# Mixtures of experts written out over 16 units, output products in halves, and key products one step earlier, in a fused two-layer kernel

## The chip, the cores and the metric

The kernel runs on one core of one Trainium2 chip. The metric is the device time of one execution in microseconds (us). A core has a matrix engine (TensorE, PE in the profile, with its weight loads as PEld), a vector engine (VectorE, DVE), an activation engine (ScalarE, ACT), a general engine (GpSimd, POOL) and an engine that issues transfers (SyncE, SP). Each runs its own list of instructions and waits on semaphores for the others. TensorE writes to PSUM, which is used here as eight banks of 128 x 512 floats, numbered 0 to 7.

## The reference: what is computed

A batch of 16 x 64 = 1024 tokens of width 128 goes through two layers of three blocks each; every block is added to its input. Cut to what matters here:

```python
# layer 0
x = x + cross_attention(layernorm(x), ctx)       # ctx: 16 x 1601 x 128, one head
x = x + causal_self_attention(layernorm(x))      # 16 heads
x = x + mixture0(layernorm(x))
# layer 1
x = x + transformer(layernorm(x), ctx, mask)     # cross-attention, 16 heads, 1601 keys;
                                                 # self-attention; feed-forward; a layernorm after each
x = x + quantised_attention(layernorm(x))
x = x + mixture1(layernorm(x))

def mixture0(x):                                 # 8 experts, 2 of them per token
    tok_w = weights_of_the_top_2(x @ gate)       # tokens x 8, zero elsewhere
    g, u = x @ w1[e], x @ w3[e]                  # 128 -> 512, for every expert e
    return sum over e of (silu(g) * u) @ w2[e] * tok_w[:, e]

def mixture1(x):                                 # the same with relu(x @ W1[e] + b1[e]),
    ...                                          # no second product, and b2[e] on the output
```

## The kernel before

**The mixtures** (`e0` in layer 0, `e1` in layer 1) compute every expert for every token. The work comes in 16 units: one expert `e` times one half `t` of the tokens (512). A unit has four first products `h0` to `h3`, one for each 128 of the 512 inner columns, and one output product `y`. A first product multiplies in split precision: weights and tokens are held as a high and a low part (`QS` holds the weights' parts, `QB` the tokens'), and three matmuls of 128x512 are added up, so 6 matmuls a step in `e0` (w1 and w3) and 3 in `e1`. `y` is 16 matmuls of 128x128, from the gated inner values (`hidT`, named `PT` or `work_area` in the rows, by turns from unit to unit) and `w2` (named `expert_area`); a row of the trace counts two for each of these, so 32.

The units run in loops of four rounds; a round is two experts (`j`) times two halves (`t`). TensorE, ScalarE, VectorE and GpSimd have such a loop each; in `e1` the first round is written out and three are looped; SyncE loops over three rounds of loads, since the first two experts are loaded ahead. All matmuls are recorded at line 270, in a helper. In a round the steps stand in the order of `EXPERT_STEPS`:

```python
for n in range(len(JT)):
    EXPERT_STEPS += [("h", n, 0), ("h", n, 1)] + ([("y", n - 1, None)] if n else []) + [("h", n, 2), ("h", n, 3)]
EXPERT_STEPS.append(("y", len(JT) - 1, None))
```

So inside a round the output product of a unit stands in the middle of the next unit's first products, and that of the round's fourth unit stands directly behind its own `h3`. Around the steps:

- In `e0` step `c` writes banks 2(c%2) and 2(c%2)+1; ScalarE takes silu of the first (line 651) and VectorE multiplies it with the second into `hidT` (line 667), the gating. A first product waits for the gating of two steps before. In `e1` step `c` writes bank 2(c%2), and ScalarE adds the bias and takes relu (line 654); a first product waits for that pass of two steps before.
- `y` of half `t` writes one bank, 4+t. Behind it VectorE adds its four quarters, each multiplied by the expert's column of weights, to `x` (four instructions at line 672, each linked by a wait to the one before).
- That column is read from `wcol`, into which VectorE copies two columns of `tok_w` at the head of each round (line 660, two copies), behind the fourth unit's additions of the round before. The first first-product of a round waits for the second copy.
- Weights lie in two buffers (`j`). Expert e+2 may be loaded into the buffer of e when the output product of e's second half is done: SyncE waits for it and issues three transfers (line 588), GpSimd waits for them and makes the parts (lines 573 and 575, in pairs; two pairs in `e0`, one in `e1`), and the first product of expert e+2 waits for the last part.
- Before `e0` and `e1` VectorE routes: the last step makes `tok_w` (line 541). VectorE also splits the tokens, ahead of routing.

**The cross-attention of layer 1** runs over 16 slots, one batch each, and a slot is 13 steps; in step k TensorE does the scores of 128 keys and the value products of earlier ones for the current batch. Beside them it prepares the next batch: 26 matmuls that give maxima (`m0` to `m25`, read by VectorE at line 1601; in the rows `PS<-KS,QM`), which the table `UNITS` gives to steps and banks (0, 1 or 7); and the items of the table `SIDE`, one per step, in bank 7: value products `v0` to `v3` and key products `k0` to `k3` (in the rows `ctxT,w_L_xattn_ck_w`). A key product is copied by ScalarE (`prT`), split by GpSimd into `kh` and `kl` (lines 1046 and 1048), and sent by SyncE's transfers into `KS`, stacked as the maxima need them. `IN_BANK7` is the order in which the items use bank 7. The loop over slots covers ten of them; the others are written out.

## Time and profile before

| what | value |
|---|---|
| time, median of 3 runs | 1298.47 us (1297.81 to 1303.3) |
| the profiled execution: its time / its span | 1301.03 us / 1299.2 us |
| PE busy | 1044.6 us, 80% of the span |
| PEld busy | 767.6 us, 59% |
| DVE / ACT / POOL busy | 664.2 / 498.5 / 345.9 us (51%, 38%, 27%) |
| share of PE in the chain that ended last | 47%, of it 42 points at line 270 |

The span runs from the first to the last instruction of the profiled execution; all places in the rows below are microseconds from its start. Busy times are sums over the whole span, over stages that have different limits: an engine with 80% may be full in one stage and wait in another. The granted clock (PEclk) is the share of full speed that TensorE was given. The first mixture lies at about 217 to 393 us, the cross-attention of layer 1 at about 430 to 910, the second mixture from about 1170 to the end.

### The profile page before, as it was taken

What the parts mean: (1) busy time and instruction counts of PE and PEld (TensorE: products, weight loads), DVE (VectorE), ACT (ScalarE), POOL (GpSimd) and SP (SyncE); (2) the same over time, 40 slices, a digit from 0 to 9 for tenths busy, and PEclk for the clock granted to TensorE, in tenths of its full rate; (3) what the DMA queues carried; (4) which work ended last, traced back from release to release, by engine and by line L of the source; (5) the groups of instructions that cost most, each with busy time, mean ns of one, the idle gap of its engine ahead of it and who ended that gap; (6) DMA issues with size and microseconds to landing.
All of it is one profiled execution on the core that took longest, in us unless ns stands there. A gap on an engine that the chain in (4) does not pass through costs nothing.

```text
span 1299.2 us, 24638 instructions
## 1 busy us (share of the span) xinstructions
PE 1044.6 (80%) x9486; PEld 767.6 (59%) x9486; DVE 664.2 (51%) x1318; ACT 498.5 (38%) x657; POOL 345.9 (27%) x360
## 2 busy tenths in 40 slices
PE   5998674998892799999999999999767524748888
PEld 3676453877771366666666666666535312537777
DVE  3445656343343555566666666666175477663111
ACT  1442261222221155555655555555524102302333
POOL 1100303112202534444444444444140013020110
PEclk9998885999997789999999999999987867759999
DMA  7584010010202444444444444433000000101110
GB/s 243 176 309 195 1 49 0 25 48 24 99 0 48 105 110 118 102 111 111 117 110 110 110 110 104 111 97 79 2 1 2 0 0 1 33 0 34 33 32 16
DMA packets 54241, 96.81 MB, mean 75 GB/s; under 512 B 15704, under 2 KB 31856, under 8 KB 54176
## 3 DMA queue, kind: packets, MB, share of 16 engines
q1 hardware_dynamic: 54176, 95.90, 26.8%
q8 instruction: 46, 0.75, 0.2%
q14 instruction: 19, 0.16, 0.0%
HBM read 40.97 MB, written 13.84 MB: 42 GB/s over the span
## 4 chain that ended last, share of the span: by engine, by line
PE 47%; issue 19%; DVE 12%; POOL 12%; ACT 4%; DMA 2%; SPq 2%; POOLq 0%; DVEq 0%; ACTq 0%
PE PS L270 42%; POOL kl L1048 4%; POOL kh L1046 3%; PE PS L1222 2%; DVE u_all L283 2%; DMA KS<-kl 2%; POOL QB L1031 1%; PE PS L362 1%; PE PS L300 1%; POOL rstd_all L289 1%; PE PS L1255 1%; DVE x L672 1%; SPq L890 1%; ACT work_area L412 1%; DVE stats_all L275 1%
## 5 line engine op out<-in xcount | busy, mean ns | idle before, releaser
L1601 DVE TENSOR_REDUCE mx<-PS 128x1 f32<-128x512 f32 (+2 forms) x416 | 257.2, 666 | 183.4 <-PE PS L270 182.4
L1185 ACT ACTIVATE PT<-PS 128x1024 f32<-128x1024 f32 (+1 forms) x208 | 210.6, 1021 | 64.4 <-PE PS L270 63.0
L270 PE MATMUL PS<-QB,QS 128*128 128x512 f32 x576 | 162.6, 431 | 23.1 <-DVE wcol L660 21.7
L270 PE MATMUL PS<-QB,KS 128*128 128x256 f32 (+1 forms) x832 | 162.4, 321 | 0.4 <-DMA QB<-nml 0.3
L270 PE MATMUL PS<-KS,QM 128*128 128x512 f32 (+1 forms) x512 | 145.6, 385 | 21.1 <-DMA KS<-kl 19.8
L270 PEld LDWEIGHTS PS<-QB,QS 128*128 128x128 f32 x576 | 111.1, 204 | 62.3 <-issue 26.7
L270 PEld LDWEIGHTS PS<-QB,KS 128*128 128x128 f32 (+1 forms) x832 | 116.2, 188 | 36.5 <-issue 25.0
L672 DVE SCALAR_TENSOR_TENSOR x<-PS,wcol,x 128x128 f32<-128x128 f32 x128 | 44.9, 351 | 139.6 <-PE PS L270 136.2
L270 PEld LDWEIGHTS PS<-KS,QM 128*128 128x128 f32 x512 | 80.1, 194 | 42.1 <-issue 30.1
L270 PEld LDWEIGHTS PS<-expert_area,work_area 128*128 128x128 f32 (+2 forms) x1000 | 79.1, 174 | 25.9 <-ACT work_area L415 12.3
L270 PE MATMUL PS<-expert_area,work_area 128*128 128x128 f32 (+3 forms) x1000 | 82.4, 258 | 12.9 <-DVE work_area L667 5.9
L300 PE MATMUL PS<-consts,u_all 128*128 128x128 f32 x64 | 15.6, 426 | 90.5 <-DVE u_all L283 69.9
L651 ACT ACTIVATE work_area<-PS 128x512 f32<-128x512 f32 x64 | 38.3, 599 | 128.8 <-PE PS L270 128.8
L573 POOL TENSOR_TENSOR QS<-expert_area,consts 128x512 fp32r<-128x512 f32 x24 | 25.0, 1041 | 219.5 <-DMA expert_area<-in_L_ffn_experts_w 123.1
L1046 POOL TENSOR_TENSOR kh<-prT,consts 128x512 fp32r<-128x512 f32 x32 | 33.6, 1051 | 168.6 <-ACT prT L1163 168.6
L270 PE MATMUL PS<-ctxT,w_L_xattn_ck_w 128*128 128x512 f32 (+1 forms) x128 | 63.0, 575 | 15.8 <-ACT prT L1163 12.4
L270 PE MATMUL PS<-PT,work_area 128*32 128x128 f32 (+1 forms) x1664 | 67.5, 280 | 2.7 <-ACT PT L1185 2.7
L270 PE MATMUL PS<-PT,early 128*32 128x128 f32 (+1 forms) x1664 | 67.0, 279 | 2.3 <-ACT PT L1185 2.3
L300 PEld LDWEIGHTS PS<-consts,u_all 128*128 128x128 f32 x64 | 12.6, 224 | 92.2 <-DVE u_all L283 52.5
L270 PE MATMUL PS<-w_L_xattn_cv_w,ctxT 128*128 128x128 f32 (+1 forms) x416 | 64.2, 294 | 0.4 <-ACT work_area L1152 0.4
L270 PEld LDWEIGHTS PS<-expert_area,PT 128*128 128x128 f32 x512 | 59.6, 192 | 1.5
L270 PE MATMUL PS<-expert_area,PT 128*128 128x128 f32 x512 | 59.8, 275 | 0.0
(254 smaller groups left out, 1534.4 us busy)
## 6 DMA issues: line engine op xcount, KB each, us to landing
KS<-kh SPq DMA_DIRECT2D x128, 128.0 KB, 2.4
ctxT<-context_transposed SPq DMA_DIRECT2D x16, 800.5 KB, 4.3
context_transposed<-transposed SPq DMA_DIRECT2D x14, 800.5 KB, 10.2
KS<-kh SPq DMA_DIRECT2D x128, 72.1 KB, 2.1
KS<-kl SPq DMA_DIRECT2D x64, 128.0 KB, 2.4
context<-in_ctx SPq DMA_DIRECT2D x8, 768.0 KB
expert_area<-in_L_ffn_experts_w SPq DMA_DIRECT2D x24, 256.0 KB, 3.0
KS<-kl SPq DMA_DIRECT2D x64, 72.1 KB, 2.1
```

The source lines that it names most:

```text
L270: return T.matmul(o, l, r, start=start, stop=stop, **k)
L275: V.bn_stats(stats_all[:, t, :], src[:, t, :]).then_inc(ln_stats, 1)
L283: V.tensor_scalar(dst[:, t, :], src[:, t, :], mv_all[:, t, 0:1], rstd_all[:, t:t + 1], ALU.subtract, ALU.mult).then_inc(ln_xn, 1)
L300: last = T.transpose(PS[:, 512 * (6 + h) + 128 * t:512 * (6 + h) + 128 * t + 128], src[:, 4 * h + t, :], ident)
L573: P[name + "_g"].done(G.tensor_tensor(hi, w[:, j, :], one.broadcast_to([128, FF]), ALU.mult), f"w{2 * k + 1}hi{j}")
L651: ins = S.activation(g_act[:, c % 2, :], bank(2 * (c % 2)), ACT.Silu)
L672: last = V.scalar_tensor_tensor(x[:, 4 * t + q, :], PS[:, 512 * (4 + t) + q * 128:512 * (4 + t) + (q + 1) * 128], wcol[:, j, 4 * t + q:4 * ...
L1046: P["keys_g"].done(G.tensor_tensor(kh[:, c0:c0 + cw], src, one.broadcast_to([128, cw]), ALU.mult), f"kh{m}")
L1048: P["keys_g"].done(G.tensor_tensor(kl[:, c0:c0 + cw], src, kh[:, c0:c0 + cw], ALU.subtract), f"kl{m}")
L1185: P["exp_a"].done(S.activation(PT[0:rows, par, :], PS[0:rows, 1024 + 1024 * par:2048 + 1024 * par], ACT.Exp), f"e{k}")
L1222: last = T.transpose(PS[:, 512 * (4 + g % 2) + 128 * j:512 * (4 + g % 2) + 128 * j + rows], ctx_nat[n % 4][0:rows, b, k0 + j, :], consts[0 ...
L1601: P["max_v"].done(V.reduce_max(mx[:, p:p + len(parts), c:c + 1], bank(bk, cw * len(parts)).rearrange("q (p k) -> q p k", k=cw), AX), f"m{m}")
```

## The change

The loops over rounds go: `e0` and `e1` are written out over 16 units on all engines, and weights, waits and transfers name their expert directly. With them go `wcol`, its copies and the wait for them; the additions read `tok_w` by its column. `y` is cut into two halves, 8 matmuls each, one behind `h1` and one behind `h3` of the next unit, so that every unit but the last has the same order: h0 h1 y(n-1, first half) h2 h3 y(n-1, second half). The halves write banks 4+t and 6+t. In `e1` the four first products of a unit have a bank each (0 to 3), and a first product waits for ScalarE's pass of the same step of the unit before. The additions are two behind each half, unlinked, with a new semaphore `_q` that counts the first one of each pair. In the cross-attention the third maximum that uses bank 7 moves from step 6 to step 8, and `k0` and `k1` from steps 7 and 8 to steps 6 and 7.

The diff, cut:

```diff
-        wcol = sb("wcol", [128, 2, PAIRS])
...
-        JT = [(j, t) for j in range(2) for t in range(2)]
+        UNITS_ET = [(e, t) for e in range(EXPERTS) for t in range(2)]
...
-        for n in range(len(JT)):
-            EXPERT_STEPS += [("h", n, 0), ("h", n, 1)] + ([("y", n - 1, None)] if n else []) + [("h", n, 2), ("h", n, 3)]
-        EXPERT_STEPS.append(("y", len(JT) - 1, None))
+        for n in range(len(UNITS_ET)):
+            before = [[("y", n - 1, h)] if n else [] for h in range(2)]
+            EXPERT_STEPS += [("h", n, 0), ("h", n, 1)] + before[0] + [("h", n, 2), ("h", n, 3)] + before[1]
+        EXPERT_STEPS += [("y", len(UNITS_ET) - 1, h) for h in range(2)]
...
-            for j in range(2):
-                G.wait_ge(P[name + "_w"][j], 48 * i + 48)
+            for e in range(EXPERTS):
+                j = e % 2
+                G.wait_ge(P[name + "_w"][j], 48 * (e // 2 + 1))
...
-            for j in range(2):
-                moe_load(name, srcs, j, j)
-            with sp.Fori(0, EXPERTS // 2 - 1) as i:
-                for j in range(2):
-                    at(sp, name + "_p", f"y{j}1", i)
-                    moe_load(name, srcs, 2 * i + 2 + j, j)
+            for e in range(EXPERTS):
+                if e >= 2:
+                    at(sp, name + "_p", f"y{e - 2}11")
+                moe_load(name, srcs, e, e % 2)
...
-                    if c >= 2:
-                        at(T, used, step_name("h", n, c - 2), i)
+                    if not gated:
+                        if n:
+                            at(T, used, step_name("h", n - 1, c))
+                    elif c >= 2:
+                        at(T, used, step_name("h", n, c - 2))
                     elif n:
-                        at(T, used, step_name("h", n - 1, c + 2), i)
-                    elif c == 0 and not isinstance(i, int):
-
-                        at(T, name + "_v", "w1", i)
+                        at(T, used, step_name("h", n - 1, c + 2))
...
-                        o = bank(2 * (c % 2) + k)
+                        o = bank(2 * (c % 2) + k if gated else c)
...
-                at(T, used, step_name("h", n, 3), i)
...
+                at(T, used, step_name("h", n, 3))
                 if n >= 2:
-                    at(T, name + "_v", step_name("y", n - 2, None), i)
-                for q in range(4):
...
+                    at(T, name + "_v", step_name("y", n - 2, c))
...
+                for q in (2 * c, 2 * c + 1):
+                    for f in CH:
+                        last = mm(bank(4 + t + 2 * c)[:, 128 * (q % 2):128 * (q % 2) + 128],
+                                  hidT[n % 2][:, f, q * 128:(q + 1) * 128], w2[:, j, f, :], start=f == 0, stop=f == FC - 1)
...
-            for j in range(2):
-                vdone(V.tensor_copy(wcol[:, j, :].unsqueeze(2), tok_w[:, :, bass.ds(2 * i + j, 1)]), name + "_v", f"w{j}", i)
...
-                for q in range(4):
+                if n >= 2:
+                    V.wait_ge(P[name + "_q"], 2 * (n - 2) + c + 1)
+                    at(V, name + "_v", step_name("y", n - 2, c))
+                for q in (2 * c, 2 * c + 1):
                     last = V.scalar_tensor_tensor(x[:, 4 * t + q, :],
...
-                                                  wcol[:, j, 4 * t + q:4 * t + q + 1], x[:, 4 * t + q, :],
+                                                  tok_w[:, 4 * t + q, e:e + 1], x[:, 4 * t + q, :],
                                                   ALU.mult, ALU.add)
-                    if q < 3:
-                        link(last)
...
+                    if q % 2 == 0:
+                        last.then_inc(P[name + "_q"], 1)
...
-                         (6, (0, 1, 7)), (7, (0, 1)), (8, (0, 1)), (9, (0, 1, 7)), (10, (0,))):
+                         (6, (0, 1)), (7, (0, 1)), (8, (0, 1, 7)), (9, (0, 1, 7)), (10, (0,))):
...
-        SIDE = {1: "sum", 2: "v0", 3: "v1", 4: "v2", 5: "v3", 7: "k0", 8: "k1", 11: "k2", 12: "k3"}
-        IN_BANK7 = ["m4", "sum", "v0", "v1", "v2", "v3", "m17", "k0", "k1", "m24", "nm", "k2", "k3"]
+        SIDE = {1: "sum", 2: "v0", 3: "v1", 4: "v2", 5: "v3", 6: "k0", 7: "k1", 11: "k2", 12: "k3"}
+        IN_BANK7 = ["m4", "sum", "v0", "v1", "v2", "v3", "k0", "k1", "m21", "m24", "nm", "k2", "k3"]
...
-            with pe.Fori(0, EXPERTS // 2) as i:
-                moe_tensor("e0", True, i)
+            moe_tensor("e0", True)
```

TensorE in `e0`, before: the round's end, from the third unit's output product (`expert_area,PT`) over the fourth unit's `h2` and `h3` (`QB,QS`) and its output product (`expert_area,work_area`) to the loop's branch.

```order
L270 MATMUL PS<-expert_area,PT 128x128 x16
L229 REGISTER_ALU
L270 MATMUL PS<-QB,QS 128x512 x6
L229 REGISTER_ALU
L270 MATMUL PS<-QB,QS 128x512 x6
L229 REGISTER_ALU x2
L270 MATMUL PS<-expert_area,work_area 128x128 x16
L1311 REGISTER_ALU
L1311 COMPARE_AND_BRANCH
```

And after, from the first unit on: its four first products with the second unit's `h0` and `h1` (36 matmuls), then half an output product, two first products, half an output product, and so on.

```order
L261 MATMUL PS<-QB,QS 128x512 x36
L261 MATMUL PS<-expert_area,PT 128x128 x8
L261 MATMUL PS<-QB,QS 128x512 x12
L261 MATMUL PS<-expert_area,PT 128x128 x8
L261 MATMUL PS<-QB,QS 128x512 x12
L261 MATMUL PS<-expert_area,work_area 128x128 x8
L261 MATMUL PS<-QB,QS 128x512 x12
```

Between any two pieces of outputs there are now two first products, at what were the round's edges too; no branch is left.

VectorE in `e0`, before, at a round's head: the copies of two columns of `tok_w`, and the first gating behind them.

```order
L660 COPY wcol<-tok_w 128x8
L229 ISA
L660 ISA [waits e0_v]
L660 COPY wcol<-tok_w 128x8
L229 REGISTER_ALU
L229 ISA [waits e0_v]
L667 TENSOR_TENSOR PT<-work_area,PS 128x512 [waits e0_a]
```

After, from the last step of routing on:

```order
L532 TENSOR_TENSOR tok_w<-tok_w,hot 128x64 [waits dve_link]
L656 TENSOR_TENSOR PT<-work_area,PS 128x512 [waits e0_a,r0_v]
L656 TENSOR_TENSOR PT<-work_area,PS 128x512 [waits e0_a] x3
L656 TENSOR_TENSOR work_area<-work_area,PS 128x512 [waits e0_a] x2
L664 SCALAR_TENSOR_TENSOR x<-PS,tok_w,x 128x128 [waits e0_p]
L664 SCALAR_TENSOR_TENSOR x<-PS,tok_w,x 128x128
```

The copies are gone and the gating follows the routing; the additions come in pairs, the first pair after six gatings.

TensorE in a slot of the cross-attention, before, steps 6 to 8: scores (`QB,KS`), value products (`PT,work_area`), maxima (`KS,QM`) and the key products (`w_L_xattn_ck_w`) `k0` and `k1`.

```order
L270 MATMUL PS<-QB,KS 128x256 x4
L270 MATMUL PS<-KS,QM 128x512 x3
L270 MATMUL PS<-PT,work_area 32x128 x8
L270 MATMUL PS<-QB,KS 128x256 x4
L270 MATMUL PS<-KS,QM 128x512 x2
L270 MATMUL PS<-PT,work_area 32x128 x8
L270 MATMUL PS<-ctxT,w_L_xattn_ck_w 128x512
L270 MATMUL PS<-QB,KS 128x256 x4
L270 MATMUL PS<-KS,QM 128x512 x2
L270 MATMUL PS<-PT,work_area 32x128 x8
L270 MATMUL PS<-ctxT,w_L_xattn_ck_w 128x512
```

And after, the same steps:

```order
L261 MATMUL PS<-QB,KS 128x256 x4
L261 MATMUL PS<-KS,QM 128x512 x2
L261 MATMUL PS<-PT,work_area 32x128 x8
L261 MATMUL PS<-ctxT,w_L_xattn_ck_w 128x512
L261 MATMUL PS<-QB,KS 128x256 x4
L261 MATMUL PS<-KS,QM 128x512 x2
L261 MATMUL PS<-PT,work_area 32x128 x8
L261 MATMUL PS<-ctxT,w_L_xattn_ck_w 128x512
L261 MATMUL PS<-QB,KS 128x256 x4
L261 MATMUL PS<-KS,QM 128x512 x3
L261 MATMUL PS<-PT,work_area 32x128 x8
```

Each key product stands one step further up, and the step with three maxima is now the one behind them.

## Rows read from the trace of the kernel before

**Rows 1.** Busy time by stretch: us, PE, PEld, DVE, ACT, POOL, PEclk, DMA share, GB/s

```profile
262.40:306.60 44.20, 39.80 (x224) 32.97 (x225) 16.97 (x34) 10.87 (x17) 9.19 (x8) 0.96 0.11 36
647.00:708.00 61.00, 58.47 (x660) 41.22 (x659) 37.05 (x63) 35.52 (x46) 28.21 (x37) 1.00 0.44 110
```

**Rows 2.** Timeline, PE in `e0`: start, us, operation, [idle before <-what ended it]

```profile
255.86 3.83 PE L270 MATMUL PS<-expert_area,work_area 128*128 128x128 f32 x32 [1.48 <-DVE work_area L667]
262.46 10.76 PE L270 MATMUL PS<-QB,QS 128*128 128x512 f32 x36 [2.76 <-DVE wcol L660]
...
286.06 6.11 PE L270 MATMUL PS<-QB,QS 128*128 128x512 f32 x24
292.01 3.73 PE L270 MATMUL PS<-expert_area,PT 128*128 128x128 f32 x32
295.50 3.04 PE L270 MATMUL PS<-QB,QS 128*128 128x512 f32 x12
```

**Rows 3.** Timeline, DVE in `e0`

```profile
216.62 0.22 DVE L541 TENSOR_TENSOR tok_w<-tok_w,hot 128x64 f32<-128x64 f32 x1
...
259.74 1.51 DVE L672 SCALAR_TENSOR_TENSOR x<-PS,wcol,x 128x128 f32<-128x128 f32 x4 [4.00 <-PE PS L270]
261.84 0.49 DVE L660 COPY wcol<-tok_w 128x8 f32 x2 [0.59 <-DVE x L672]
...
391.88 1.51 DVE L672 SCALAR_TENSOR_TENSOR x<-PS,wcol,x 128x128 f32<-128x128 f32 x4 [4.00 <-PE PS L270]
```

**Rows 4.** Timeline, PE: a pair of first products in `e0`, and in `e1`

```profile
241.89 3.05 PE L270 MATMUL PS<-QB,QS 128*128 128x512 f32 x12
...
1192.33 1.64 PE L270 MATMUL PS<-QB,QS 128*128 128x512 f32 x6
```

**Rows 5.** Timeline, SP's queue and POOL in `e0`: weight loads and splits

```profile
242.34 1.39 SPq L588 DMA_DIRECT2D expert_area<-in_L_ffn_experts_w  x3
...
249.97 1.27 POOL L575 TENSOR_TENSOR QS<-expert_area,QS 128x512 fp32r<-128x512 f32 x1
...
294.55 1.27 POOL L575 TENSOR_TENSOR QS<-expert_area,QS 128x512 fp32r<-128x512 f32 x1
```

**Rows 6.** Timeline, PE and DVE in `e1`

```profile
1175.29 3.84 PE L270 MATMUL PS<-expert_area,PT 128*128 128x128 f32 x32
...
1185.60 3.40 PE L270 MATMUL PS<-QB,QS 128*128 128x512 f32 x12
1188.84 3.73 PE L270 MATMUL PS<-expert_area,PT 128*128 128x128 f32 x32
...
1194.74 3.84 PE L270 MATMUL PS<-expert_area,work_area 128*128 128x128 f32 x32 [0.78 <-ACT work_area L654]
1201.06 6.36 PE L270 MATMUL PS<-QB,QS 128*128 128x512 f32 x18 [2.48 <-DVE wcol L660]
...
1217.53 3.40 PE L270 MATMUL PS<-QB,QS 128*128 128x512 f32 x12
...
1295.02 1.51 DVE L672 SCALAR_TENSOR_TENSOR x<-PS,wcol,x 128x128 f32<-128x128 f32 x4 [4.57 <-PE PS L270]
```

**Rows 7.** Timeline, SP's queue and POOL in `e1`: weight loads and splits

```profile
1187.06 1.18 SPq L588 DMA_DIRECT2D b<-in_L_ffn_b  x1
...
1193.02 1.28 POOL L575 TENSOR_TENSOR QS<-expert_area,QS 128x512 fp32r<-128x512 f32 x1
...
1222.96 1.27 POOL L575 TENSOR_TENSOR QS<-expert_area,QS 128x512 fp32r<-128x512 f32 x1
```

**Rows 8.** Timeline, PE and POOL in a slot of the cross-attention

```profile
796.21 0.73 PE L270 MATMUL PS<-KS,QM 128*128 128x512 f32 x2 [0.87 <-DMA KS<-kl]
...
826.37 0.73 PE L270 MATMUL PS<-KS,QM 128*128 128x512 f32 x2 [0.71 <-DMA KS<-kl]
...
820.94 1.29 POOL L1048 TENSOR_TENSOR kl<-keys_f,kh 128x512 fp32r<-128x512 f32 x1
```

**Rows 9.** Waits of all engines: who <- what: us in total, times, longest

```profile
PE PS L270 <- DMA KS<-kl: 19.8, 16, 4.4
```

More of the change, by code:

```diff
@@ L632, in moe_tensor, with moe_scalar @@
                     continue
-                at(T, used, step_name("h", n, 3), i)
-                if n == 0 and isinstance(i, int):
-                    at(T, name + "_v", "w1", i)
+                at(T, used, step_name("h", n, 3))
                 if n >= 2:
-                    at(T, name + "_v", step_name("y", n - 2, None), i)
-                for q in range(4):
-                    for c in CH:
-                        last = mm(PS[:, 512 * (4 + t) + q * 128:512 * (4 + t) + (q + 1) * 128],
-                                  hidT[n % 2][:, c, q * 128:(q + 1) * 128], w2[:, j, c, :], start=c == 0, stop=c == FC - 1)
-                P[name + "_p"].done(last, step_name("y", n, None))
-        def moe_scalar(name, gated, i, beside={}):
+                    at(T, name + "_v", step_name("y", n - 2, c))
+                elif (name, n, c) == ("e1", 0, 1):
+                    at(T, "r1_v", "end")
+                for q in (2 * c, 2 * c + 1):
+                    for f in CH:
+                        last = mm(bank(4 + t + 2 * c)[:, 128 * (q % 2):128 * (q % 2) + 128],
+                                  hidT[n % 2][:, f, q * 128:(q + 1) * 128], w2[:, j, f, :], start=f == 0, stop=f == FC - 1)
+                P[name + "_p"].done(last, step_name("y", n, c))
+        def moe_scalar(name, gated, beside={}):
             for kind, n, c in EXPERT_STEPS:
@@ L1019, in _ @@
             ln_all_gpsimd(2)
-            with g.Fori(0, EXPERTS // 2) as i:
-                moe_gpsimd("e0", True, i)
-            g.wait_ge(P["e0_v"].sem, 4 * P["e0_v"].n)
+            moe_gpsimd("e0", True)
+            g.wait_ge(P["e0_v"].sem, P["e0_v"].n)
             G.memset(VA[0], 1.0).then_inc(consts_ready, 1)
@@ L1093, in _ @@
             ln_all_gpsimd(8)
-            with g.Fori(0, EXPERTS // 2) as i:
-                moe_gpsimd("e1", False, i)
+            moe_gpsimd("e1", False)
         @block.scalar
@@ L1137, in _ @@
             route_scalar("r0")
-            with act.Fori(0, EXPERTS // 2) as i:
-                moe_scalar("e0", True, i)
-            act.wait_ge(P["e0_v"].sem, EXPERTS // 2 * P["e0_v"].n)
+            moe_scalar("e0", True)
+            act.wait_ge(P["e0_v"].sem, P["e0_v"].n)
             S.activation(QS[:, :, :].rearrange("p g t -> p (g t)"), consts[:, C_QROW:C_QROW + 1].broadcast_to([128, 4 * TOKENS]),
@@ L1198, in _ @@
             attn_scalar("a2", scale=unit[:, 0:1])
-            moe_scalar("e1", False, 0, {(0, 1): lambda: route_scalar("r1")})
-            with act.Fori(0, EXPERTS // 2 - 1) as i:
-                moe_scalar("e1", False, i + 1)
+            moe_scalar("e1", False, {(0, 1): lambda: route_scalar("r1")})
         @block.tensor
```

80 lines of the change are left out of this document (36 added, 44 removed).

## The prediction

> **What bounds the kernel now.** I read the busy time by stretches first. In a round of the first mixture TensorE works 39.80 of 44.20 us, at a mean granted clock of 0.96; VectorE, ScalarE and GpSimd work 17, 11 and 9. In the stretch of the layer-1 cross-attention it works 58.47 of 61.00 at 1.00 [rows 1]. So TensorE sets the time in both stages, and what can be won is its idle time and the slow matmuls that follow it. Next I read its own rows, where a bracket gives the idle time ahead of a row and what ended it.
>
> In the first mixture a unit in the middle of a round takes 9.44 us (286.06 to 295.50), 5.95 of first products and 3.49 of output matmuls [rows 2]. At a round's end two holes follow each other. The last output block (255.86) waits 1.48 for the last gating, since nothing stands between the products and the outputs that need them. The next round's first product (262.46) waits 2.76 for `wcol`, the copy of the gate columns at line 660. That copy is queued on VectorE behind the four additions of the last unit (259.74, 1.51 long) and the loop's edge, 0.59 idle (261.84) [rows 3]. After that hole the 36 matmuls of a round's opening take 10.76 us [rows 2]; three times twelve at the pace of the unbroken row, 2.90 each (below), plus the 0.6 of waits that they hold, would be 9.3. So a hole costs about 1.5 more in slow matmuls.
>
> The second mixture has the same edge, 0.78 and 2.48 [rows 6]. In the cross-attention the idle time that comes back in nearly every slot (one batch's pass of 13 steps) is the wait of maximum m0 for stacked keys: 16 waits, 19.8 us in total, the longest 4.4 [rows 9]; two of them are 796.21 and 826.37, one slot apart [rows 8].
>
> **The change, part by part: first mixture (e0).** First the pace. Twelve first products end 3.05 us after they start, six end after 1.64 [rows 4]; the difference over six is 0.235 each. With about 0.08 more for the first one behind an output block, a group of twelve costs 2.90, one of six 1.49. An output block costs 3.49; it already holds 0.08 of overlap with what follows, which two half blocks hold twice, so 3.41. A unit is then 2 x 2.90 + 3.41 = 9.2 (9.3 without that overlap), if TensorE never waits.
>
> Does it wait? Product h2 needs the gating of h0. Now half an output block, 1.7, and h1, 1.45, stand between them. The latency it must cover is what the round's end bares: 1.48 with nothing between [rows 2]. So the short waits inside a round (9.44 against 9.2) go, and so does the 1.48 at the edge, since y(n-1) now has the next unit's h0 and h1, and the earlier unit's second half, ahead of it. The `wcol` copies and their wait go: `tok_w` is read by its column. The three inner holes with their slow openings go with them.
>
> The opening: the products no longer wait for `wcol`, so h(0,0) and h(0,1) run while VectorE still routes. Their gating cannot start before VectorE has finished `tok_w` at 216.84 [rows 3]; with 0.7 for the gating, h(0,2) starts at about 217.6. Left from there: 2.9 (rest of unit 0), 15 x 9.2 = 138.0, the last output block 3.5, and two additions after it with their latency 1.0 (before: four linked ones, 1.51). For slow matmuls at the opening I add 1.5, the price of a hole (bounds 0 and 3).
>
> What is late next is the **load of expert e+2**. It may start when the last output matmul of expert e is done, and in the new order one unit, 9.2 us, lies between that and its first use; in the loop the holes lay there as well. The chain is: SyncE's three issues (242.34, 1.39), landing, four splits on GpSimd. From 241.89, where that output block ends, to the end of the last split, 251.24, it is 9.35; for the next even load, 286.06 to 295.82, it is 9.76 [rows 2, 4, 5]. So each of six loads holds TensorE for 0.2 to 0.6, with its own wake-up up to 1.0: I take 0.5, 3.0 together (bounds 0 and 6).
> End of e0: 217.6 + 2.9 + 138.0 + 3.5 + 1.0 + 1.5 + 3.0 = 367.5, against 391.88 + 1.51 = 393.39 now [rows 3]: **25.9 gained** (22 to 30).
>
> **Second mixture (e1).** Up to the first output block (1175.29) the path runs over routing and the bias matmuls, which the change leaves; a faster h(0,0..3) only waits for `tok_w`. From there two edits act. The four banks let a product wait for the ScalarE pass of a whole unit earlier, not of two products earlier: six cost 1.49 instead of half of 3.24 (1185.60 to 1188.84, the 3.49 of the outputs taken off 6.73) [rows 4, 6]. A unit is 2 x 1.49 + 3.41 = 6.4. The order and the removed wait act as in e0. Sum: 1175.29 + 1.75 + 1.49 + 1.75 (half, two products, half) + 14 x 6.4 + 3.5 + 1.0 = 1274.4. The loads have only 6.4 to hide in. The usual chain is 6.7 (1217.53 to 1224.23), the first one 8.7 (1185.60 to 1194.30), whose last issue took 1.18 us [rows 6, 7]: 5 x 0.3 + 2.3 = 3.8 (bounds 1 and 7). End 1278.2 against 1295.02 + 1.51 = 1296.53 [rows 6]: **18.3 gained** (15 to 21).
>
> **Cross-attention.** Key products k0 and k1 move one step forward, in front of the maximum that shared bank 7; that one moves behind them, from step 6 to step 8. A slot is 30.16 long (796.21 to 826.37), a step 2.3; less the matmuls that change sides, k1 comes 2.0 earlier. With it moves the whole tail of the chain: ScalarE's copy, the split `kl` on GpSimd (820.94, 1.29 long), the DMAs into `KS`, whose landing ends m0's wait at 826.37 [rows 8]. GpSimd and SyncE are idle at that point, so nothing they had queued is in the way. The mean wait without the longest is (19.8 - 4.4) / 15 = 1.03 [rows 9], under 2.0, so nearly all go. The longest is in the first slot, where there are no maxima to move past: it stays. I leave 1 for the two next longest, up to 1 for the moved maximum, which now has k1's copy just ahead of it in its bank: **13.5 gained** (9 to 15).
>
> **Sum.** 25.9 + 18.3 + 13.5 = 57.7. The profiled execution took 1301.03 us, its span 1299.2; less 57.7 that is 1243.3. It lay 2.56 above the median of the runs, 1298.47, so the median should be 1298.47 - 57.7 = 1240.8, say 1241.
>
> **A page on this.** TensorE's clock is told by the rows: after a wait of 1.48 the output block takes 3.83, hardly longer than the 3.73 of others [rows 2], and with waits of 0.7 to 0.9 in every slot the cross-attention stays at 1.00, the level of 2.4 GHz [rows 1, 8]. After 2.76 of idle the matmuls are slow. The Trainium skill speaks against the four banks here: its page "TensorE: Matmul & The Clock Gate", section "A second HAM failure mode: psum-queue depth-cycling", says that a kernel which cycled through PSUM banks had many short idles between groups of matmuls, and its clock swung between the levels. The rows just named agree with no fall at such short waits, so by them the sum stands; by the page it would be the first rival.
>
> **Rivals.**
> (a) *The clock falls at every load wait.* Each of twelve waits then costs the price of a hole, 1.5 to 1.7: 20 us, 1261. For it: the waits come back every two units, on a regular beat. Against it: the 1.48 wait above did not do it. 0.07.
> (b) *The key move buys nothing:* m0's wait is replaced by one of the moved maximum for bank 7, or of the next for VectorE, which now has three maxima in each of two steps in a row. The two orders give VectorE the same matmuls by the end of the second step, so I hold it small. 1241 + 13.5 = 1254. 0.12.
> (c) *The load chain grows and sets the pace: slower.* Place: the first product of experts 2 to 7, in both mixtures. An expert's two units then take one unit plus the chain. To give back 57.7 and pass 0.5% (6.5 us) the chain must be 5.4 longer on each of twelve loads: 15 in e0, 12 in e1. Seen: at most 9.8 in e0's rows and 8.7 in e1's, where one issue stretched from some 0.4 to 1.18 [rows 7]. 1305 and more. 0.03. The Trainium skill's page "Runtime: NRT & Kernel Launch", section "Instruction fetch mechanics", says that a taken branch can stall the fetch while straight-line code is fetched ahead, mostly hidden; the stretched issue is at a loop's first pass, which agrees, and by that rule writing the loops out makes this rival less likely.
> (d) *The holes are filled by another wait,* for a reason that no row shows, and the mixtures take what they took: within 0.5%. 0.03.
>
> **How the numbers follow.** The forecast has 0.75: 1241, by itself 1233 to 1249 (the bounds above, not all on one side). For 8 in 10 the range reaches to (b): 1231 to 1254. About 0.5% is what a measurement of this kernel tells from no change; faster by more has the forecast, (a) and (b), 0.94; within it (d), 0.03; slower (c), 0.03.
>
> **What would show it.** In the changed profile: no TensorE idle time ended by a copy of gate columns; units of e0 9.2 to 9.3 apart and of e1 6.4, with a wait ahead of each expert's first product ended by GpSimd's second split, 0.2 to 1.0 in e0 and about 0.3 in e1; clock at 1.00 through both mixtures; slots some 0.9 shorter, with waits for `KS` left only in the first ones. I am wrong if units stay above 9.4 or 6.7, if an expert's wait is over 1.5, or if waits on bank 7 stand in the slots.

## The result and the profile after

The changed kernel takes 1237.25 us (median of 4 runs, 1233.52 to 1238.93), the kernel before in the same rounds 1298.64. The ratio is 0.9516, with a 95% interval of 0.9484 to 0.9548: 61 us less. The forecast was 1241, with 1231 to 1254 as its range.

Of the profile's page, the busy times of the engines (us, share of the span, instructions):

```profile
span 1236.8 us, 24084 instructions
...
PE 1021.8 (83%) x9486; PEld 766.7 (62%) x9486; DVE 656.6 (53%) x1302; ACT 494.4 (40%) x654; POOL 345.7 (28%) x360
```

The span fell by 62.4 and TensorE's busy time by only 22.8: most of the gain is idle time, the rest is matmuls that ran at the slow clock and no longer do, and short waits that the rows of before hold without a bracket. Busy time by stretch, in the columns of [rows 1]: the whole first mixture, a stretch of the cross-attention, the whole second mixture.

```profile
217.00:366.90 149.90, 146.32 (x886) 127.34 (x884) 63.52 (x128) 37.70 (x64) 27.59 (x24) 1.00 0.14 43
616.00:714.00 98.00, 96.88 (x1100) 69.26 (x1100) 62.15 (x103) 59.09 (x77) 44.76 (x60) 1.00 0.45 113
1128.20:1234.10 105.90, 103.67 (x716) 93.88 (x716) 21.95 (x66) 41.24 (x60) 13.84 (x12) 1.00 0.13 33
```

TensorE is busy for 98% of both mixtures, at a granted clock of 1.00. Its rows in the first mixture, which answer to [rows 2]:

```profile
212.00 5.47 PE L261 MATMUL PS<-QB,QS 128*128 128x512 f32 x12
217.77 6.15 PE L261 MATMUL PS<-QB,QS 128*128 128x512 f32 x24 [0.30 <-DVE PT L656]
...
237.51 1.95 PE L261 MATMUL PS<-expert_area,work_area 128*128 128x128 f32 x16
239.21 3.04 PE L261 MATMUL PS<-QB,QS 128*128 128x512 f32 x12
242.09 1.95 PE L261 MATMUL PS<-expert_area,PT 128*128 128x128 f32 x16
...
246.68 1.95 PE L261 MATMUL PS<-expert_area,PT 128*128 128x128 f32 x16
249.02 3.04 PE L261 MATMUL PS<-QB,QS 128*128 128x512 f32 x12 [0.39 <-POOL QS L569]
...
341.25 1.95 PE L261 MATMUL PS<-expert_area,PT 128*128 128x128 f32 x16
344.06 3.04 PE L261 MATMUL PS<-QB,QS 128*128 128x512 f32 x12 [0.87 <-POOL QS L569]
```

No row waits for gate columns. Half an output product and two first products follow each other every 4.58 (237.51 to 242.09), a unit every 9.17. What is left are six waits for the last split, ahead of an expert's first product. The bracket understates them: without a wait a half block is followed after 1.70 (237.51 to 239.21), here after 2.34 and 2.81. So the first wait costs 0.64 and not 0.39, the longest 1.11 and not 0.87. The six cost 4.0 by spacing. The split that the first of them waits for is this one, as in [rows 5]; it ends at 248.87:

```profile
247.60 1.27 POOL L569 TENSOR_TENSOR QS<-expert_area,QS 128x512 fp32r<-128x512 f32 x1
```

VectorE opens and closes the stage with these rows, which answer to [rows 3]:

```profile
216.77 0.22 DVE L532 TENSOR_TENSOR tok_w<-tok_w,hot 128x64 f32<-128x64 f32 x1
...
366.24 0.61 DVE L664 SCALAR_TENSOR_TENSOR x<-PS,tok_w,x 128x128 f32<-128x128 f32 x2 [1.18 <-PE PS L261]
```

TensorE in the second mixture, answering to [rows 6], with an expert's wait in it, and VectorE's last row:

```profile
1135.94 1.95 PE L261 MATMUL PS<-expert_area,PT 128*128 128x128 f32 x16
1137.64 1.64 PE L261 MATMUL PS<-QB,QS 128*128 128x512 f32 x6
1139.12 1.95 PE L261 MATMUL PS<-expert_area,work_area 128*128 128x128 f32 x16
...
1161.82 1.95 PE L261 MATMUL PS<-expert_area,PT 128*128 128x128 f32 x16
1164.72 1.64 PE L261 MATMUL PS<-QB,QS 128*128 128x512 f32 x6 [0.95 <-POOL QS L569]
```

```profile
1233.50 0.61 DVE L664 SCALAR_TENSOR_TENSOR x<-PS,tok_w,x 128x128 f32<-128x128 f32 x2 [1.18 <-PE PS L261]
```

A half step is 3.18, a unit 6.36. The wait at 1164.72, expert 3, is the longest of the stage (1.20 by spacing; all together 2.9). Ahead of it stands a stretched issue: two transfers of that expert took SyncE 1.75 us, the same two of every other expert that is loaded in this stage 0.82.

```profile
1157.43 1.75 SPq L582 DMA_DIRECT2D expert_area<-in_L_ffn_W  x2
```

In the cross-attention the row of the waits view that answers to [rows 9], and a slot's first maximum, which answers to [rows 8]; it follows the scores directly and has no bracket:

```profile
PE PS L261 <- DMA KS<-kl: 5.7, 3, 4.8
```

```profile
753.62 1.04 PE L261 MATMUL PS<-QB,KS 128*65 128x256 f32 x4
754.50 0.62 PE L261 MATMUL PS<-KS,QM 128*128 128x512 f32 x2
```

The stages of all profiles are in one table, worked out from rows: each mixture from the end of its routing (`tok_w`) to the end of its last addition, the cross-attention from the first maximum to the start of the last matmul of scores. The median of the kernel before was 1298.64 beside the changed one, and 1300.7, 1301.6 and 1302.2 in the three groups of runs below.

| kernel | e0 | cross-attention | e1 | median |
|---|---|---|---|---|
| before | 176.55 | 501.56 | 125.68 | 1298.64 |
| changed | 149.86 | 485.48 | 105.91 | 1237.25 |
| changed, once more | 149.79 | 484.28 | 107.46 | 1237.11 |
| keys_only | 176.52 | 480.91 | 124.49 | 1280.59 |
| keys_back | 148.87 | 496.52 | 108.61 | 1253.81 |
| keys_alone | 149.86 | 498.02 | 106.72 | 1250.93 |
| written_out | 171.58 | 505.05 | 124.57 | 1297.07 |
| no_copies | 158.14 | 500.26 | 114.75 | 1270.24 |
| whole_y | 151.47 | 485.58 | 104.13 | 1237.86 |
| two_banks | 150.17 | 481.51 | 108.10 | 1236.77 |
| round_edges | 147.53 | 485.58 | 104.67 | 1231.00 |
| load_dose | 179.21 | 485.13 | 107.49 | 1270.07 |
| early_load | 145.84 | 484.21 | 103.04 | 1229.31 |
| early_load, once more | 145.83 | 482.05 | 103.04 | 1229.92 |

In the five profiles whose first mixture has the code of the changed kernel, that stage takes 148.87 to 150.17, by its load waits. The cross-attention spreads over 480.9 to 485.6 with one step table and over 496.5 to 505.1 with the other; the second mixture spreads by up to 2.7 for the same code, by its load waits too. So a few microseconds are read from stages and rows, not from medians.

### The profile page after: what moved, and what is told of

Same layout as the page of the kernel before. It is cut to its first block, busy times and chain, and to the rows that moved or that the text cites. A ratio compares the mean times of both kernels' runs of the same rounds, so it can differ in the third digit from the quotient of the medians.

```text
span 1236.8 us, 24084 instructions
## 1 busy us (share of the span) xinstructions
PE 1021.8 (83%) x9486; PEld 766.7 (62%) x9486; DVE 656.6 (53%) x1302; ACT 494.4 (40%) x654; POOL 345.7 (28%) x360
## 4 chain that ended last, share of the span: by engine, by line
PE 66%; DVE 14%; POOL 6%; ACT 5%; DMA 4%; issue 3%; SPq 2%; POOLq 0%; DVEq 0%; ACTq 0%
PE PS L261 60%; PE PS L1212 2%; DMA expert_area<-in_L_ffn_experts_w 2%; DVE u_all L274 2%; PE PS L353 1%; POOL QS L569 1%; ACT PT L1177 1%; POOL QS L567 1%; PE PS L291 1%; POOL rstd_all L280 1%; ACT work_area L403 1%; PE PS L1245 1%; DVE stats_all L266 1%; DVE work_area L452 1%; DVE smax L451 1%
## 5 line engine op out<-in xcount | busy, mean ns | idle before, releaser
L261 PE MATMUL PS<-QB,QS 128*128 128x512 f32 x576 | 153.5, 411 | 4.4 <-POOL QS L569 4.0
L261 PEld LDWEIGHTS PS<-QB,QS 128*128 128x128 f32 x576 | 106.1, 193 | 28.8 <-issue 4.9
L261 PEld LDWEIGHTS PS<-KS,QM 128*128 128x128 f32 x512 | 80.7, 193 | 26.3 <-issue 13.5
L664 DVE SCALAR_TENSOR_TENSOR x<-PS,tok_w,x 128x128 f32<-128x128 f32 x128 | 39.0, 347 | 97.0 <-PE PS L261 97.0
L261 PE MATMUL PS<-expert_area,PT 128*128 128x128 f32 x512 | 62.4, 275 | 0.0
```

Source lines behind the costliest of these rows:

```text
L261: return T.matmul(o, l, r, start=start, stop=stop, **k)
L664: last = V.scalar_tensor_tensor(x[:, 4 * t + q, :], bank(4 + t + 2 * c)[:, 128 * (q % 2):128 * (q % 2) + 128], tok_w[:, 4 * t + q, e:e + 1 ...
```

## The experiments

**The three stages apart.** keys_only is the kernel before with the new step table, keys_back the changed kernel with the old one. The edit, one way or the other:

```diff
-                         (6, (0, 1, 7)), (7, (0, 1)), (8, (0, 1)), (9, (0, 1, 7)), (10, (0,))):
+                         (6, (0, 1)), (7, (0, 1)), (8, (0, 1, 7)), (9, (0, 1, 7)), (10, (0,))):
...
-        SIDE = {..., 7: "k0", 8: "k1", 11: "k2", 12: "k3"}
+        SIDE = {..., 6: "k0", 7: "k1", 11: "k2", 12: "k3"}
...
```

> The kernel before with nothing changed but the step table of the cross-attention: k0 and k1 in steps 6 and 7, the third maximum of bank 7 in step 8. Theory (the three stages add up, and the lead of the keys is what brings the slots their gain): the mixtures stay at 176.6 and 125.7 us, the cross-attention goes from 501.6 to about 485.4, as in the changed kernel, and the median falls by about 16, to 1282 to 1284. Rival (part of the slots' gain in the changed kernel comes from the earlier end of the first mixture, by transfers that start at another time): a fall of under 13.

> The changed kernel with the step table of before, so the two mixtures alone. Theory (they add up): the mixtures take 149.9 and 105.9 us as in the changed kernel, the cross-attention is back at about 501, the time is 1252 to 1255, about 45.5 below the kernel before. Rival: writing the loops out has cost something elsewhere, such as stretched issues of SyncE around the cross-attention, and the stages outside the mixtures are longer by 2 or more than in the kernel before.

The stages add up: each kernel has the stages of the parts it holds. The table is worth 20 us by the first pair (ratio 0.9858, interval 0.9832 to 0.9883), where some 16 were expected, the mixtures 47 by the second (0.9644, 0.9600 to 0.9688). In keys_back no stretch between the mixtures or behind them is more than 0.4 longer than before; the one ahead of the first mixture, whose code is the same in all kernels, is 1.06 longer, inside its spread (214.7 to 220.0 over all profiles). The two sum to 67 and not 61, mainly because the cross-attention is 4.6 shorter in keys_only than in the changed kernel and 5.0 shorter in keys_back than before. The last section says where most of the 4.6 lies.

**Did the maximum have to move?** keys_alone moves k0 and k1 and leaves the third maximum in step 6, ahead of k0 in bank 7.

> The changed kernel with the key products k0 and k1 in steps 6 and 7, but the third maximum left in step 6, ahead of k0 in bank 7. Theory (the maximum had to move for the keys to move): k0 then waits for VectorE to have read the last of three maxima that TensorE writes within 0.9 us; VectorE needs 0.67 for each, about 2.0 in a row, and only one block of value products (0.57) stands between, so TensorE waits 0.6 to 1.0 in each slot at k0; the cross-attention takes 495 to 501 us instead of 485.4, and nearly all of the gain of the keys is given back. Rival (the lead alone does it and the maximum is incidental): 485 to 488, no wait ahead of k0.

The theory held. The waits view, and the place in a slot:

```profile
PE PS L261 <- DVE mx L1586: 15.9, 18, 1.2
PE PS L261 <- DMA KS<-kl: 6.6, 3, 4.3
```

```profile
753.65 1.12 PE L261 MATMUL PS<-ctxT,w_L_xattn_ck_w 128*128 128x512 f32 x2 [1.01 <-DVE mx L1586]
```

The waits for keys are gone but for the first ones (6.6 in all; 5.7 in the changed kernel), and one of 1.01 for VectorE stands ahead of k0. The stage is back at 498.

**The mixtures step by step.** written_out is the kernel before with its loops written out and nothing else (`with pe.Fori(0, EXPERTS // 2) as i:` becomes `for i in range(EXPERTS // 2):`, on every engine). no_copies goes on from it:

```diff
-            for j in range(2):
-                vdone(V.tensor_copy(wcol[:, j, :].unsqueeze(2), tok_w[:, :, bass.ds(2 * i + j, 1)]), name + "_v", f"w{j}", i)
...
-                        at(T, name + "_v", "w1", i)
...
-                                                  wcol[:, j, 4 * t + q:4 * t + q + 1], x[:, 4 * t + q, :],
+                                                  tok_w[:, 4 * t + q, 2 * i + j:2 * i + j + 1], x[:, 4 * t + q, :],
```

> The kernel before with the loops over rounds of both mixtures written out on all engines, and nothing else: the copies of gate columns, the order, the undivided output products, the banks and the step table stay. Theory (the copy and the order make the edges, not the loop): at a round's edge the copies start some 0.4 us sooner behind the additions, since VectorE's branch (0.59 idle in the rows) goes; TensorE still waits about 2.3 for them and its matmuls behind the hole are still slow. First mixture 176.6 - 3 x 0.4 = 175, second 125.7 - 1 = 125, the time 1 to 3 us below before. Rival (the loop itself is the cost): the wait falls below 1.5, the clock stays, and the first mixture comes to 165 or less.

> The same with the copies gone as well: the additions read the gate table by its column and TensorE's wait for the copy is dropped; the order of before stays, with the undivided output product of a round's fourth unit directly behind its h3. Theory (most of the mixtures' gain is the copy's): first mixture as with undivided products in the changed kernel, 151.5, and three edges more at 1.48 + 0.25: 156.7. Second mixture, with two banks and undivided products, a unit of 6.73 and three edges at 0.78 + 0.25: 111.5 to 112.5. No load waits. The copy is then worth 18 to 19 us of the first mixture's 26.7 and 13 of the second's 19.8, and all that the changed kernel adds (halves, four banks, one order throughout) 7 and 6. Rival (the hole ahead of y is what makes the clock fall): 161 or more in the first mixture.

Two edges of the first mixture in written_out, and one in no_copies:

```profile
258.26 3.84 PE L270 MATMUL PS<-expert_area,work_area 128*128 128x128 f32 x32 [1.41 <-DVE work_area L667]
264.11 9.29 PE L270 MATMUL PS<-QB,QS 128*128 128x512 f32 x36 [2.02 <-DVE wcol L660]
...
306.08 10.75 PE L270 MATMUL PS<-QB,QS 128*128 128x512 f32 x36 [2.02 <-DVE wcol L660]
```

```profile
253.44 3.84 PE L270 MATMUL PS<-expert_area,work_area 128*128 128x128 f32 x32 [1.41 <-DVE work_area L662]
257.03 9.27 PE L270 MATMUL PS<-QB,QS 128*128 128x512 f32 x36
```

Without the loop the hole shrinks from 2.76 to 2.02 (0.55 of it is the gap of 0.59 ahead of VectorE's copies [rows 3], now 0.04), and in this execution two of three edges keep the clock: 9.29 and 9.30 for 36 matmuls at 264.11 and 349.51, 10.75 at 306.08 (the row 349.51 is like 264.11). Before, the same 36 took 10.76, 10.72 and 10.49. So the loop was worth 3 x 0.74 + 2 x 1.46 = 5.1 of the first mixture (5.0 measured), more than the 1.5 expected: a small cut in the hole took the clock's fall away with it. In the second mixture the stage is 1.1 shorter, which is no more than its spread: keys_only, with the loops, has 124.49. The time fell by 5 (0.9954, 0.9931 to 0.9977). The copies were worth 13.4 and 9.8 more, with the loop 18.4 and 10.9 (18 to 19 and 13 were expected); order, halves and banks bring the last 8.3 and 8.8. My 156.7 and 112 for no_copies were too low by 1.4 and 3: a unit is 9.5 there and not 9.44, and the second mixture's first output block ran slow (5.47, elsewhere 3.84).

**Are halves needed, are four banks needed?** whole_y puts both halves of an output product behind h1; two_banks gives the second mixture its two banks and its wait of two products before again.

```diff
-            EXPERT_STEPS += [("h", n, 0), ("h", n, 1)] + before[0] + [("h", n, 2), ("h", n, 3)] + before[1]
+            EXPERT_STEPS += [("h", n, 0), ("h", n, 1)] + before[0] + before[1] + [("h", n, 2), ("h", n, 3)]
```

```diff
-                    if not gated:
-                        if n:
-                            at(T, used, step_name("h", n - 1, c))
-                    elif c >= 2:
+                    if c >= 2:
...
-                        o = bank(2 * (c % 2) + k if gated else c)
+                        o = bank(2 * (c % 2) + k)
...
```

> The changed kernel with both halves of an output product behind h1 of the next unit, none behind h3: the loops stay written out, the banks and the additions stay as they are. Theory (the halves brought the short waits inside a round): in the first mixture h0 and h1 of a unit stand directly behind h2 and h3 of the last, so a unit is again about 9.44 instead of 9.17, 15 x 0.27 = 4 us on the stage (149.9 to 154). In the second mixture four banks leave a whole unit to ScalarE, so nothing changes there: 105.9. Rival (the halves are not needed once the edges are gone): 149.9 and 105.9.

> The changed kernel with the first products of the second mixture in banks 0 and 2 as before, each waiting for ScalarE's pass of two products before; the halves stay. My prediction put the fall of a unit from 6.73 to 6.4 down to the four banks: then a unit goes back to about 6.7 and the second mixture from 105.9 to about 111. Rival (the halves alone do it): half an output product, 1.7 us, and another first product, 0.75, now stand between any product and the pass it needs, which covers a pass of some 0.6 with its latency; then the unit stays at 6.36, the stage at 106, and the four banks bring nothing that the halves had not brought.

whole_y, TensorE in the first and in the second mixture:

```profile
236.20 3.73 PE L261 MATMUL PS<-expert_area,work_area 128*128 128x128 f32 x32
239.69 6.13 PE L261 MATMUL PS<-QB,QS 128*128 128x512 f32 x24
245.65 3.73 PE L261 MATMUL PS<-expert_area,PT 128*128 128x128 f32 x32
...
1147.88 3.73 PE L261 MATMUL PS<-expert_area,PT 128*128 128x128 f32 x32
1151.37 3.04 PE L261 MATMUL PS<-QB,QS 128*128 128x512 f32 x12
1154.25 3.73 PE L261 MATMUL PS<-expert_area,work_area 128*128 128x128 f32 x32
```

In the first mixture a unit is 9.45 again, 15 x 0.28 = 4.2 more, as expected. The last block, directly behind its h3, waits another 1.4. But the stage grew by only 1.6: no row waits for a split any more. The output product that releases a load is done in the middle of a unit and not at its end, so that 12.4 us (two first products and a unit) and not 9.2 lie between it and the first use. The halves won 4.2 inside and 1.4 at the end, and lost 4.0 to the loads. In the second mixture a unit is 6.37 and the load waits are gone too, so it is faster than the changed kernel. two_banks in the second mixture:

```profile
1160.87 1.95 PE L261 MATMUL PS<-expert_area,work_area 128*128 128x128 f32 x16
...
1164.05 1.95 PE L261 MATMUL PS<-expert_area,work_area 128*128 128x128 f32 x16
...
1213.92 1.64 PE L261 MATMUL PS<-QB,QS 128*128 128x512 f32 x6 [1.79 <-POOL QS L569]
```

The half step is 3.18 with two banks too. The stage is longer only by its load waits: 5.1 by spacing here, 2.9 in the changed kernel, and 103.0 is left in both. So either edit alone, halves or four banks, brings a unit to 6.4; the second of them adds nothing.

**The order at a round's edge.** round_edges puts both halves of every fourth unit's output directly behind its own h3, as before, with no copies.

```diff
-            before = [[("y", n - 1, h)] if n else [] for h in range(2)]
+            before = [[("y", n - 1, h)] if n % 4 else [] for h in range(2)]
...
+            if n % 4 == 3:
+                EXPERT_STEPS += [("y", n, h) for h in range(2)]
```

> The changed kernel, but after every fourth unit both halves of its output product stand directly behind its own h3, as at the end of a round before; the loops stay written out, and no copy of gate columns comes back. Theory (an edge has two holes, of which the order owns the first and the copy the second): in the first mixture TensorE waits 1.48 and some 0.25 of restart for the last gating at three inner edges, and no longer between y and the next h0; the clock does not fall at 1.5 us of idle; the stage is 149.9 + 3 x 1.7 = 155. In the second mixture the edge costs 0.78 + 0.25 each: 105.9 + 3.1 = 109. The load behind an edge starts no later than now, so its wait does not grow. Rival (the slow openings belong to the first hole): 3 x 1.5 more in the first mixture, 159 or above.

```profile
246.56 1.95 PE L261 MATMUL PS<-expert_area,PT 128*128 128x128 f32 x16
248.34 3.74 PE L261 MATMUL PS<-expert_area,work_area 128*128 128x128 f32 x32
251.83 9.21 PE L261 MATMUL PS<-QB,QS 128*128 128x512 f32 x36
```

Both theories fell. The output block (248.34) waits 0.08 and not 1.48: the second half of the earlier unit (246.56) stands between h3 and it, and that alone covers the gating. I had reckoned the edge of an undivided block. And the stage got faster than the changed kernel's, 147.53, since no load wait is left: at an edge an odd expert's output is done two pairs of first products (2 x 2.88) sooner, and an even expert's load has the round's extra output block to hide in. An edge costs 0.08 and two gaps of 0.2 in the 36 products (9.05 from 251.83 to 260.88 against 3 x 2.88), three of them 1.5.

**What a load wait costs.** load_dose repeats GpSimd's last split in the first mixture once for expert 3, up to five times for expert 7.

> The changed kernel with the last split of GpSimd repeated in the first mixture: not for experts 0 to 2, once more for expert 3, twice for expert 4, up to five times for expert 7, each 1.27 us and some 0.1 of wait, with the same values. Theory: each hole ahead of an expert's first product grows by 1.37 per repeat and by nothing else as long as the clock stays at 1.00; holes of 1.5 leave it there, and from about 2.7 us on the matmuls behind a hole run slow, which costs up to 1.5 us each. Sum: 15 x 1.37 = 20.5, and 3 to 4 falls, 5: the stage is 149.9 + 20.5 + 0 to 6 = 170 to 177. The rival on the clock (it falls at any of these waits) wants slow matmuls behind the hole of expert 3 already, and 1.5 us there beyond the 1.37.

The products behind each of the five holes:

```profile
272.05 3.04 PE L261 MATMUL PS<-QB,QS 128*128 128x512 f32 x12 [1.70 <-POOL QS L575]
...
293.77 4.36 PE L261 MATMUL PS<-QB,QS 128*128 128x512 f32 x12 [3.15 <-POOL QS L575]
...
318.02 5.46 PE L261 MATMUL PS<-QB,QS 128*128 128x512 f32 x12 [4.36 <-POOL QS L575]
...
345.10 5.46 PE L261 MATMUL PS<-QB,QS 128*128 128x512 f32 x12 [5.79 <-POOL QS L575]
...
374.14 5.08 PE L261 MATMUL PS<-QB,QS 128*128 128x512 f32 x12 [7.64 <-POOL QS L575]
```

A hole of 1.70 leaves twelve matmuls at 3.04. One of 3.15 makes them 4.36, longer ones 5.1 to 5.5, where the next rows are slower by up to 0.45 as well. The rival on the clock falls for waits of the changed kernel's size. The stage grew by 29.4, to 179.2, more than the 170 to 177 expected: 20.4 of holes, and 9.0 of slow matmuls, 1.3 to 2.9 for each of four (1.32, 2.42 + 0.35, 2.42 + 0.45, 2.04). I had allowed 6, at 1.5 each, and a fall cost more.

**Taking the load waits away.** early_load starts the loads of w1 and w3 when the splits that read them are done, and those of w2 as now:

```diff
+                if e >= 2:
+                    at(G, name + "_p", f"h{e - 2}13")
-                G.wait_ge(P[name + "_w"][j], 48 * (e // 2 + 1))
+                G.wait_ge(P[name + "_w"][j], (32 if gated else 16) * (e // 2 + 1))
...
-            for e in range(EXPERTS):
-                if e >= 2:
-                    at(sp, name + "_p", f"y{e - 2}11")
-                moe_load(name, srcs, e, e % 2)
+            for e in range(2):
+                load_first(name, srcs, e)
+                load_second(name, srcs, e)
+            for e in range(2, EXPERTS + 2):
+                if e < EXPERTS:
+                    at(sp, name + "_g", f"w{1 if srcs[1] is None else 3}lo{e - 2}")
+                    load_first(name, srcs, e)
+                if e >= 4:
+                    load_second(name, srcs, e - 2)
...
+                if t == 0 and c == 0:
+                    T.wait_ge(P[name + "_w2"][j], 16 * (e // 2 + 1))
```

> The changed kernel with the load of an expert taken apart. w1 and w3 are read by GpSimd's splits alone, so the loads of expert e+2 for them start when the splits of expert e are done; the splits of e+2 wait for them and for the last first product of e; w2 waits for the last output product of e as now, on its own semaphore, which TensorE waits for ahead of that expert's first output product; the biases of the second mixture wait for ScalarE's last pass of e. Theory (the twelve load waits cost what the spacing of the rows shows, 4.0 us in the first mixture, 2.9 in the second): they vanish, the stages take 145.9 and 103.0, the time falls by 6.9 against the changed kernel, to about 1230. Rival (the bracketed idle alone is the price: 2.6 + 1.5): 4 us. Rival (the earlier splits and transfers collide with what runs then): less than 3.

> The changed kernel once more, beside the next one on the same chip, for the spread of its stages from execution to execution: first mixture 149 to 150.5, second 105 to 109 (its load waits differed by 2 between profiles), cross-attention 481 to 486; median 1233 to 1239.

> The changed kernel with the loads taken apart, once more, beside the changed kernel on the same chip. If the loads are the whole of what TensorE still waits for in the mixtures, its stages are again 145.8 and 103.0, and its time 6 to 9 below the changed kernel's.

GpSimd's splits, with what they wait for now, and the whole stage by busy time:

```profile
247.86 1.04 POOL L571 TENSOR_TENSOR QS<-expert_area,consts 128x512 fp32r<-128x512 f32 x1 [13.56 <-PE PS L261]
```

```profile
217.94:363.80 145.86, 144.41 (x884) 126.90 (x884) 63.47 (x129) 37.50 (x63) 27.67 (x24) 1.00 0.12 37
```

The splits wait for TensorE's last use of the old parts and no longer for a transfer; no TensorE row of either mixture waits for a split. The stages are 145.84 and 103.04, to a tenth what the spacing foretold (149.86 - 4.0, 105.91 - 2.9), twice. On one chip it takes 1229.9 beside the changed kernel's 1237.1. Against the kernel before its ratio is 0.9450 (0.9424 to 0.9476) and 0.9463 (0.9433 to 0.9493). So it is faster than the kernel before, and than the changed kernel by some 7 us, which its two stages show as well.

## Why the prediction was right, point by point

- **Bounds.** Right: TensorE set the time, and the stages' gains are idle time and slow matmuls. 25.9 was forecast for the first mixture and 26.7 came, 18.3 for the second and 19.8, 13.5 for the cross-attention and 16.1; all other stretches grew by 0.1 in sum.
- **The pace.** 9.2 and 6.4 were forecast, 9.17 and 6.36 came.
- **The copies.** Right, and the largest part: 13.4 and 9.8 by themselves. That the loop's edge, which I lumped with them, held 5.0 of the first mixture, 2.9 of it by the clock, was not in the sum as a term.
- **The 1.48 at the edge.** It went, but I gave three things ahead of y(n-1) as the cover; the earlier unit's second half alone does it.
- **The opening.** Mis-sized: I added 1.5 for slow matmuls. The slow ones are h0 and h1 (5.47 for twelve), which run while VectorE still routes; the 24 behind them took 6.15.
- **The loads.** The mechanism was right, the sizes off: 3.0 forecast and 4.0 paid, 3.8 and 2.9. I had taken 0.5 a wait; in the first mixture they cost 0.5 to 1.1 by spacing, about 0.25 more than their brackets. In the second I had set 2.3 aside for a stretched issue at expert 2; it came at expert 3, where the wait cost 1.20. My mark for being wrong, a wait over 1.5, was not passed here, but keys_back, with the same mixtures, has one of 2.09 at expert 7.
- **The four banks.** The wrong step. I put the fall from 6.73 to 6.4 down to them. With halves two banks give the same; that the forecast number stood was luck, since the other edit bought it.
- **The cross-attention.** Short by 2.6. The wait in a common slot was 0.7 to 1.0 and cost 1.1, a slot going from 30.4 to 29.3 (mean of nine in the middle). The 1 kept for the two next longest waits was right (0.60 and 0.28); the 1 set aside for the moved maximum was not used. The nearness of the number hides two misses: up to the last slot's transposed maximum the stage fell by 19.9, and behind it, where I forecast no change, it grew by 3.8 (19.2 to 23.0; the last section).
- **Rivals.** (a) fell with the changed kernel's own rows (3.04 for twelve behind every wait) and with load_dose. (b) fell, though keys_alone shows that it would have come true had the maximum not moved. (c), the load chain, is the one that was paid, small: 6.9 in all, and whole_y shows that the new order made it. (d) fell with the first rows.
- **The pages.** The clock stayed at 1.00 in both mixtures, in the second one with two banks and with four. The Trainium skill's page "TensorE: Matmul & The Clock Gate", section "A second HAM failure mode: psum-queue depth-cycling", tells of a kernel that cycled through PSUM banks and whose clock swung; the mixtures do not show that. By the page "Runtime: NRT & Kernel Launch" of the Trainium skill, section "Instruction fetch mechanics", a taken branch may stall the fetch. The gap ahead of VectorE's copies, 0.59 with the loop and 0.04 without, would agree, though no run tells a fetch from the loop's own instructions. The stretched issue does not bear out what I made of that page: in the loop it stood at the first pass, ahead of any branch back; it is missing in written_out (0.82 and 0.51 for each expert loaded in the second mixture), but the changed kernel, which has no loop there either, has one of 1.75. Its cause is open.

## What to carry to other kernels

When work is put later to cover a wait, look for what was started by its end: here the halves covered the gating and won 4.2, and made the next weights late, which cost 4.0. A buffer that is read in two ways should be freed by each reader by itself, and each half loaded on its own. And where two edits would each remove the same wait, a matching forecast does not tell which one did: undo them one at a time.

## What the runs showed that was not expected

A hole ahead of a dense row costs more than its length once it reaches some length, and the edge is not sharp. In the mixtures holes of 1.41 to 1.79 left the clock up, 2.02 brought it down at one of three places in written_out, and 2.72 to 2.76 (before) and 3.15 and more (load_dose) did each time. In between keys_only's second mixture has 2.63, with the 18 matmuls behind it at 6.42, and 2.62, with 5.14 and a granted clock of 1.00:

```profile
1245.12 5.14 PE L270 MATMUL PS<-QB,QS 128*128 128x512 f32 x18 [2.62 <-DVE wcol L660]
```

Several short waits close together can do it too. At the last slot of the changed kernel three waits follow each other:

```profile
869.70 0.65 PE L261 MATMUL PS<-PT,work_area 65*32 65x128 f32 x16 [0.54 <-ACT PT L1177]
871.74 1.21 PE L261 MATMUL PS<-QB,KS 128*128 128x256 f32 x8 [1.40 <-DMA QB<-nml]
873.60 1.08 PE L261 MATMUL PS<-PT,early 128*32 128x128 f32 x16 [0.65 <-ACT PT L1177]
```

```profile
874.00:878.00 4.00, 4.00 (x39) 2.78 (x30) 1.65 (x2) 1.86 (x3) 0.00 (x0) 0.50 0.01 2
```

The granted clock behind them is 0.50, the level of 1.2 GHz, for some 4 us. In keys_only the middle one was 0.32, a matter of when a transfer lands, and the same blocks ran at 0.64 to 0.65 instead of 1.08:

```profile
895.81 1.23 PE L270 MATMUL PS<-QB,KS 128*128 128x256 f32 x8 [0.32 <-DMA QB<-nml]
```

The end of the cross-attention was 3.8 us shorter there (19.2 against 23.0 from the last slot's transposed maximum on). All profiles fall into these two groups: with a middle wait of 0.31 or 0.32 the end takes 19.2 and the clock stays, with one of 1.35 to 1.88 it takes 21.2 to 23.4 and the clock falls. That is most of the spread of this stage with the new step table. With the old table the end always takes 19.2, and the spread lies in single slots. The late landing comes in eight of ten profiles with k0 and k1 early and in none of the four with them late, so the move of the keys seems to bring it; why is not shown. It takes back up to 4 of the 20 that the move wins.
